# Selection by 16-bit halves and by even and odd columns, with a quarter of the row scatters in the last edge pass

**Trace summary.** The page is one execution under the profiler, slowest core; times in us unless marked ns, Lnnn a source line. Parts: engine busy times, 40 slices in busy tenths (PEclk is TensorE's granted clock), DMA queues, the critical chain, the costliest instruction groups (busy, mean ns, idle before and its releaser), DMA issues. The chain is left out here.

```text
span 4082.6 us, 90481 instructions
## 1 busy us (share of the span) xinstructions
PE 3489.8 (85%) x24452; PEld 3196.2 (78%) x24452; DVE 2850.9 (70%) x8852; ACT 2249.7 (55%) x4527; POOL 2591.5 (63%) x2712
## 2 busy tenths in 40 slices
PE   4999999999999677779989887001999999999998
PEld 3998999999999566668877775001999999999997
DVE  3888999999888676667769998673445445445444
ACT  2677677677777455554446666000555555555554
POOL 4886677777878665555556665776555555555555
PEclk8999999999999899999999999555999999999999
DMA  5987888888665477768878887553111111111110
GB/s 96 178 231 230 275 278 287 273 285 273 213 207 200 150 215 215 210 201 248 243 231 241 262 256 240 170 180 115 44 45 42 50 43 43 50 42 45 47 31 16
DMA packets 525256, 683.94 MB, mean 168 GB/s; under 512 B 100772, under 2 KB 355899, under 8 KB 524767
## 3 DMA queue, kind: packets, MB, share of 16 engines
q1 hardware_dynamic: 427058, 506.24, 40.7%
q0 software_dynamic: 93456, 173.60, 15.1%
q10 hardware_dynamic: 4400, 0.05, 0.1%
HBM read 328.59 MB, written 363.29 MB: 169 GB/s over the span
## 5 line engine op out<-in xcount | busy, mean ns | idle before, releaser
L1799 DVE TENSOR_TENSOR hid_lo<-hid,hid_hi 128x512 fp32r<-128x512 f32 x416 | 287.6, 691 | 586.1 <-ACT hid_hi L1760 586.1
L396 PE MATMUL bank<-w_hi,xt_lo 128*128 128x256 f32 x2352 | 663.8, 282 | 0.0
L395 PE MATMUL bank<-w_lo,xt_hi 128*128 128x256 f32 x2352 | 662.6, 282 | 0.0
L394 PE MATMUL bank<-w_hi,xt_hi 128*128 128x256 f32 x2352 | 662.5, 282 | 0.0
L1756 ACT ACTIVATE hid<-bank,fb_col 128x512 f32<-128x512 f32 x416 | 287.0, 690 | 553.2 <-PE bank L1697 553.2
L1015 POOL DMA_INDIRECT msg<-rows,got_src x392 | 394.5, 1006 | 285.3 <-PE bank L1063 243.6
L1063 PE MATMUL bank<-msg,same 128*128 128x256 f32 x1176 | 382.8, 408 | 157.0 <-DVE msg L1175 118.7
L1711 PE MATMUL bank<-f_hi,hid_hi 128*128 128x256 f32 x1664 | 473.2, 284 | 0.0
L1714 PE MATMUL bank<-f_lo,hid_hi 128*128 128x256 f32 x1664 | 470.9, 283 | 0.0
L1713 PE MATMUL bank<-f_hi,hid_lo 128*128 128x256 f32 x1664 | 470.6, 283 | 0.0
L395 PEld LDWEIGHTS bank<-w_lo,xt_hi 128*128 128x128 f32 x2352 | 446.5, 190 | 26.4
(11 more groups left out here) (290 smaller groups left out, 10634.2 us busy)
## 6 DMA issues: line engine op xcount, KB each, us to landing
rows<-hid SPq DMA_DIRECT2D x392, 256.0 KB
rows<-n SPq DMA_DIRECT2D x196, 256.0 KB
rows<-eo SPq DMA_DIRECT2D x392, 128.0 KB
own<-rows SPq DMA_DIRECT2D x392, 128.0 KB
xin<-in_x_dram SPq DMA_DIRECT2D x195, 256.0 KB, 3.2
out_dram<-xin SPq DMA_DIRECT2D x195, 256.0 KB, 4.2
x_dst<-xd SPq DMA_DIRECT2D x98, 256.0 KB
own<-x_dst SPq DMA_DIRECT2D x196, 128.0 KB
```

The lines of the kernel that those rows point to most:

```text
L394: nc.tensor.matmul(out_ps, hi(k), whi(k), start=False, stop=False, skip_group_check=True)
L395: nc.tensor.matmul(out_ps, hi(k), wlo(k), start=False, stop=False, skip_group_check=True)
L396: last = nc.tensor.matmul(out_ps, lo(k), whi(k), start=False, stop=(k == KC - 1), skip_group_check=True)
L1799: v_.tensor_tensor(hid_lo[:, f % 4, :], hid[:, f % 2, :], hid_hi[:, f % 4, :].bitcast(F32), ALU.subtract).then_inc(hl_done, 1)
```

**Old kernel.**

- measured time, median of 3: 4070.44 us (4068.85 to 4072.03)
- the profiled execution: 4084.46 us, span 4082.6 us
- PE, DVE, ACT, POOL busy: 85%, 70%, 55%, 63% of the span

**Computes.**

```
edge_index = stack([src, dst])                     # 25000 edges, dst ascending
x = x + gnn(layernorm(x), edge_index)              # 50000 x 256: three GCN layers
x = x + ffn(layernorm(x)[None])[0]                 # one batch of 50000 rows

def ffn(x):                                        # s = 50000, k = 25000, kk = k - 1 = 24999
    weights = (x @ wr + br)[..., 0]
    _, idx = top_k(weights, k)
    sel_idx = idx[:, :kk]
    sel = take_along_axis(x, sel_idx[:, :, None])
    h = gelu(sel @ w1 + b1)                        # 256 -> 1024
    y = (h @ w2 + b2) * weights[sel_idx]           # 1024 -> 256
    return zeros_like(x).at[sel_idx].set(y) + x
```

**Change tried.** It does six things. The weights are mapped to integers whose order is that of the floats and split into an upper and a lower half of 16 bits, each exact as a float; the search runs 8 rounds over each half with its candidates in float, so that a round needs three small VectorE operations where it needed eight, and the tie search is the same function. The rounds of MAX8 and MATCH_REPLACE8 work on 294 even and 294 odd columns in turn, 12 rounds each, write straight into the lists, and one round over all 588 columns follows, so the lists keep 25 eights. Every fourth edge tile is scattered to the output by GpSimd in the last edge pass, from `x2`, and is neither stored to `edge_out` nor loaded and scattered in the selection, which keeps 147 scatters. The ring of the selection has 7 buffers in place of 14. The clearing of `ox` is GpSimd's, before its scatters. The low parts of the FFN's weights are made at the start of VectorE's FFN block. The diff, cut to its core; blocks that are only taken out are left out here, since the listing above has them:

```diff
                 def store_edge(v):
-                    sp.wait_ge(fin3_done, v.n + 1)
-                    sp.dma_start(edge_out3[v.n], x2[:, v.at(U), :]).then_inc(OUT_ST[v.at(RING)], 16)
+                    if v.at(RING) != RING - 1:
+                        sp.wait_ge(fin3_done, v.n + 1)
+                        sp.dma_start(edge_out3[v.n], x2[:, v.at(U), :]).then_inc(OUT_ST[v.at(RING)], 16)
...
                 last_visit(sp, [(load_own(2), 0), (load_x, 3), (store_edge, 22)], 22)
-                for s in range(RING):
+                for s in range(RING - 1):
                     sp.wait_ge(OUT_ST[s], 16 * ROUNDS)
...
                     g.tensor_tensor(shift_d[:, cols], minus_d[:, cols], rs_d[:, cols], ALU.mult).then_inc(scd_done, 1)
+                def put(t):
+                    pool.wait_ge(fin3_done, t + 1)
+                    g.indirect_dma_start(out=out, out_offset=bass.IndirectOffsetOnAxis(ap=emit_i[:, t:t + 1], axis=0),
+                                         in_=x2[:, t % U, :], in_offset=None, bounds_check=N - 1,
+                                         oob_is_err=False).then_inc(OUT_ST[t % RING], 16)
...
                     pool.wait_ge(E_ST[s], 32 * ROUNDS)
-                for t in range(ET + 18):
+                for t in range(ET + 24):
                     if t < ET:
                         fetch(2, t)
+                    if t >= 24 and (t - 24) % RING == RING - 1:
+                        put(t - 24)
                     q = (t - 17) // 4
...
                                         ALU.pow).then_inc(pow3_done, 1)
+                pool.wait_ge(OUT_ST[RING - 1], 16 * ROUNDS)
...
-        BASE = K_SEL // (P * 8) + 1
+        BASE = K_SEL // (P * 8) // 2 * 2 + 1
         SPILL = 4
...
-        XO = 14
-        MIDDLE = 126
+        XO = 7
+        STORED = [t for t in range(ET) if t % RING != RING - 1]
+        MIDDLE = 120
         xo = sb("xo", [P, XO, D])
...
+                for i, t in enumerate(STORED):
+                    at_least(sp, XO_ST[i % XO], 16 * (i // XO))
+                    sp.dma_start(xo[:, i % XO, :], edge_out3[t]).then_inc(XO_LD[i % XO], 16)
                 sp.wait_ge(c_w, 1)
...
+                def scatter(i):
+                    pool.wait_ge(XO_LD[i % XO], 16 * (i // XO + 1))
+                    g.indirect_dma_start(out=out, out_offset=bass.IndirectOffsetOnAxis(ap=emit_i[:, STORED[i]:STORED[i] + 1], axis=0),
+                                         in_=xo[:, i % XO, :], in_offset=None, bounds_check=N - 1,
+                                         oob_is_err=False).then_inc(XO_ST[i % XO], 16)
...
                 g.tensor_copy(cand_no[:, :], cand_i[:, :]).then_inc(c_bits, 1)
+                g.memset(ox[:, :, :, :], 0.0)
...
+                for i in range(MIDDLE, len(STORED)):
+                    scatter(i)
                 for s in range(XO):
-                    pool.wait_ge(XO_ST[s], 16 * (ET // XO))
+                    pool.wait_ge(XO_ST[s], 16 * ((len(STORED) + XO - 1 - s) // XO))
...
                 v_.memset(least[:, :], -3.0e38)
...
                 v_.tensor_copy(number[:, :, 0:2], node_i[:, :].rearrange("p (j s) -> p j s", s=2))
...
                                       in_edges[:, :].rearrange("p (j s) -> p j s", s=2), ALU.add))
...
+                v_.tensor_scalar(w_all[:, :], w_all[:, :], br_col[:, 0:1], 0.0, ALU.add, ALU.add)
                 link(v_.tensor_scalar(w_flag[:, :], numbers, float(N), None, ALU.is_gt))
...
+                w_int = w_all[:, :].bitcast(I32)
+                link(v_.tensor_scalar(w_flag[:, :], w_int, 31, -2147483648, ALU.arith_shift_right, ALU.bitwise_or))
+                link(v_.tensor_tensor(w_map[:, :], w_int, w_flag[:, :], ALU.bitwise_xor))
+                v_.tensor_scalar(w_flag[:, :], w_map[:, :], 16, 65535, ALU.logical_shift_right, ALU.bitwise_and)
+                link(v_.tensor_scalar(w_low[:, :], w_map[:, :], 65535, None, ALU.bitwise_and))
+                v_.tensor_copy(upper[:, :], w_flag[:, :])
+                v_.tensor_scalar(lower[:, :], w_low[:, :], 1.0, None, ALU.add)
+                dve.wait_ge(c_bits, 2)
+                link(v_.tensor_tensor(bits[:, :], bits[:, :], shifts[:, :], ALU.logical_shift_left))
+                bit2 = bits[:, :].rearrange("p (d b) -> p d b", b=2)
+                v_.tensor_copy(digits[:, 0:16, 0], bit2[:, :, 1])
+                v_.tensor_copy(digits[:, 0:16, 1], bit2[:, :, 0])
+                v_.memset(digits[:, 16, :], 0)
+                link(v_.tensor_tensor(digits[:, 0:16, 2], bit2[:, :, 0], bit2[:, :, 1], ALU.bitwise_or))
+                link(v_.tensor_copy(digits_f[:, :, :], digits[:, :, :]))
                 digits_f_flat = digits_f[:, :, :].rearrange("p d k -> p (d k)")
...
+                def search(found, first, lowest, values, compare, advance, target, scratch, rounds):
...
+                    v_.memset(found[:, :], lowest)
+                    link(v_.tensor_scalar(tried[:, :], digits_f[:, 16 - rounds, :], lowest, None, ALU.add))
+                    with dve.Fori(0, rounds) as b:
+                        step = b * 3 + count[0]
+                        for k in range(3):
+                            last = v_.tensor_scalar(scratch[k], values, tried[:, k:k + 1], 0.0, compare, ALU.add,
+                                                    accum_out=cnt[:, k:k + 1])
+                        last.then_inc(c_cnt, 1)
+                        v_.tensor_scalar(ahead[:, :], digits_f_flat[:, bass.ds((b + (17 - rounds)) * 3, 3)], found[:, 0:1], None,
+                                         ALU.add).then_inc(c_step, 1)
+                        alone(dve, c_step, step + 1)
+                        alone(dve, c_tot, b + (first + 1))
+                        v_.tensor_scalar(flags[:, :], bank[6][:, 0:3], target, 0.0, advance, ALU.add,
+                                         accum_out=digit[:, 0:1]).then_inc(c_ready, 1)
+                        alone(dve, c_ready, b + (first + 1))
+                        v_.scalar_tensor_tensor(out=tried[:, :], in0=digit[:, 0:1].to_broadcast([P, 3]),
+                                                scalar=digits_f_flat[:, bass.ds((b + (16 - rounds)) * 3, 1)], in1=ahead[:, :],
+                                                op0=ALU.mult, op1=ALU.add).then_inc(c_step, 1)
+                        v_.scalar_tensor_tensor(out=found[:, :], in0=digit[:, 0:1],
+                                                scalar=digits_f_flat[:, bass.ds((b + (16 - rounds)) * 3, 1)], in1=found[:, :],
+                                                op0=ALU.mult, op1=ALU.add).then_inc(c_step, 1)
+                        alone(dve, c_step, step + 3)
+                    count[0] += 3 * rounds
+                plenty = (heavier[:, :], equal[:, :], keys[:, :])
+                search(found_u, 0, 0.0, upper[:, :], ALU.is_ge, ALU.is_ge, float(K_SEL), plenty, 8)
+                v_.tensor_scalar(equal_no[:, :], upper[:, :], found_u[:, 0:1], float(FAR), ALU.is_gt, ALU.mult)
+                link(v_.scalar_tensor_tensor(out=lower[:, :], in0=upper[:, :], scalar=found_u[:, 0:1], in1=lower[:, :],
+                                             op0=ALU.is_equal, op1=ALU.mult))
+                link(v_.tensor_tensor(lower[:, :], lower[:, :], equal_no[:, :], ALU.add))
+                dve.wait_ge(c_meta, 1)
+                v_.reciprocal(rec3[:, :, :], rec3[:, :, :]).then_inc(c_meta, 1)
+                v_.tensor_copy(meta[:, :, :, 0], w_cand[:, :, :]).then_inc(c_w, 1)
+                search(found_l, 8, 1.0, lower[:, :], ALU.is_ge, ALU.is_ge, float(K_SEL), plenty, 8)
+                v_.tensor_scalar(heavier[:, :], lower[:, :], found_l[:, 0:1], 0.0, ALU.is_gt, ALU.add,
+                                 accum_out=cnt[:, 0:1]).then_inc(c_cnt, 1)
+                link(v_.tensor_scalar(equal[:, :], lower[:, :], found_l[:, 0:1], None, ALU.is_equal))
+                link(v_.scalar_tensor_tensor(out=equal_no[:, :], in0=numbers, scalar=-float(FAR), in1=equal[:, :],
+                                             op0=ALU.add, op1=ALU.mult))
                 link(v_.tensor_scalar(equal_no[:, :], equal_no[:, :], float(FAR), None, ALU.add))
                 dve.wait_ge(c_tot, 17)
...
+                v_.tensor_scalar(need[:, :], bank[6][:, 0:1], -1.0, float(K_SEL), ALU.mult, ALU.add).then_inc(c_ready, 1)
+                dve.wait_ge(c_ready, 17)
+                search(upto, 17, 0.0, equal_no[:, :], ALU.is_le, ALU.is_lt, need[:, 0:1],
+                       (keys[:, :], equal[:, :], w_flag_f), NUMBER_DIGITS)
                 link(v_.tensor_scalar(upto_cand[:, 0:1], upto[:, :], 1.0, None, ALU.add))
                 link(v_.tensor_tensor(heavier[:, :], heavier[:, :], equal[:, :], ALU.add))
                 dve.wait_ge(c_bits, 3)
...
+                halves = (slice(0, CAND, 2), slice(1, CAND, 2))
+                for t in range(BASE // 2):
+                    for h in range(2):
+                        if t:
+                            dve.wait_ge(c_take, t * 4 - 1 + h)
```

(95 more changed lines are left out.)

**Outcome.** Run time went down by 1.4%.

The kernel with the change takes 4011.93 us as the median of 4 runs (4009.65 to 4012.72), the kernel before 4069.64 us as the median of 4 in all. The ratio is 0.9861, with a 95% interval of 0.9844 to 0.9878: 57 us less on the same scale, against the 50 us that were forecast.

A forecast was written before the change was run, and what follows sets the result against it. The selection was taken to cost what the later of GpSimd and VectorE takes, with GpSimd ending last. From 4070 us, 62 us saved there and 12 us given back in the edge pass make 4020 us, range 4002 to 4048.

The forecast's parts named there:

- The step that GpSimd ends the selection last, so that the saving is GpSimd's: Selection block: GpSimd ends last before the change; after it VectorE ends near 2720 us, GpSimd's last scatter comes near 2754 us.
- The size of the selection's saving, 62 us forecast: Selection block: ends about 62 us earlier, from 65 us of scatters less some 3 us for clearing ox.
- The 49 scatters: Selection block: taking 49 scatters out saves GpSimd 49 x 1.32 = 65 us.
- The clearing that GpSimd took over: Selection block: GpSimd clears ox before its scatters, which costs some 3 us of its saving.
- VectorE's saving: Selection block: eights fall from 71 to 27 us, search sheds 35 us net of the mapping; VectorE is off the path.
- The 12 us for the edge pass: Last edge pass: the added scatters mostly fit GpSimd's idle time but delay some gathers, giving back 12 us.
- The way to a slower kernel that the forecast named: Edge pass and FFN: scatters paid in full plus one more FFN turn give 4118 us; chance of slower 0.05.
- Its first half: Last edge pass: GpSimd becomes the limit, so 49 x 1.32 us are paid there in full; no chance of its own.
- The second half: FFN: uneven halves leave a longer list, costing one more turn, about 47 us; no chance of its own.
- The ring of 7 buffers: Selection block: slows the remaining scatters only if a buffer takes over 9.2 us to come round; counted as unlikely.

**Why the prediction was right: GpSimd set the end, and VectorE had to get out of its way.**

**The main cause.** The change is 57 us faster because 49 of the 196 indirect scatters left a block where each costs 1.28 us of GpSimd's time, on the path, and TensorE stands still, for an edge pass in which GpSimd had idle time (busy 251 of 387 us before, 290 of 389 after), and because VectorE's own chain in that block became 75 us shorter, so that it did not take over as the last. It takes both parts of the change. With the scatters moved alone the kernel was 23 us faster (ratio 0.9944) and the selection lasted 247.7 us, to VectorE's last instruction. With VectorE's part alone it did not move (1.0005, 0.9994 to 1.0015), since GpSimd ended 97 us behind VectorE. A block with two independent chains costs what the longer one takes: before 278.7 us for GpSimd and 250 for VectorE, after 207.8 and 174.

**The step that GpSimd ends the selection last, so that the saving is GpSimd's, held.** In the kernel after, VectorE's last instruction ends 33.6 us before the block does. But the forecast put it as GpSimd's saving, not VectorE's, and left unsaid that the old VectorE chain would have capped it: of the 71 us of the selection 31 came with the scatters, 4.5 with VectorE's part, and the rest only with both.

**The size of the selection's saving, 62 us forecast, was 70.9.** The 49 scatters were right: 65 us forecast, at 1.32 us each, and 62 measured, since the time from the first scatter's start to the last one's fell by 66.7 us, of which 5.0 were not the scatters' number. Missing were two things that the busy rows do not show. Two scatters were held, for 5.01 and 1.89 us in place of 0.97, while VectorE cleared and subtracted tiles of 128 x 2048, which the change moved elsewhere: 5.0 us. And GpSimd's DRAIN, which its sequencer runs at the block's end, took 3.3 us where it took 7.9. The clearing that GpSimd took over was put at 3 us; it took 1.9 us and delayed the first scatter by 0.3 us only, since before GpSimd had waited 2.25 us there for its first tile.

**VectorE's saving came out near the forecast, in part by luck.** It was forecast as 44 us for the eights (25 rounds of taking the eight largest) and 35 us for the search, and was 75.4 us in all, from 249.6 to 174.2 us of the block. The start of the eights came 31.6 us earlier. The eights themselves fell from 64.4 to 21.0 us, 43.4 us less, where the forecast took 71 - 27: both terms were 6 us too high and the errors cancel. The 71 adds busy times of a copy and a replacement that run partly side by side; the sum of the rows that it goes by is 69. With the old eights put back VectorE ended 40.6 us later, of which 7 us reached the block's end. The clearing and the two subtractions, 6.1 us of work that left this chain, bought VectorE nothing: it now waits about that much longer for the spilled numbers to come back from DRAM, as its lines before and after show:

```profile
2788.34 0.77 DVE L1562 TENSOR_SCALAR_CACHE_REDUCE equal<-keys 128x588 f32<-128x588 f32 x1 [0.82 <-DMA spread<-spill_dram]
...
2708.14 0.19 DVE L1564 TENSOR_SCALAR_CACHE_REDUCE equal<-spread 128x32 f32<-128x32 f32 x1 [7.69 <-DMA spread<-spill_dram]
```

**The 12 us for the edge pass had the right size for the wrong reason.** Measured were 11.3 us, of which 2.7 lay within the pass. The forecast put them down to gathers delayed behind scatters. From the first to the last residual (an addition that VectorE makes once a tile) the pass took 386.2 and 387.0 us in two kernels without scatters in it, 386.5, 386.7 and 388.9 us (the kernel after) in three with 49, and 390.5 us with 46: the gathers hardly minded. Their wait for TensorE to free a buffer shrank instead, as the waits of GpSimd from 2150 to 2540 us before (total, times, longest us)

```profile
POOL msg L1015 <- PE bank L1063: 111.9, 138, 3.8
```

and of GpSimd from 2130 to 2532 us after show:

```profile
POOL msg L1016 <- PE bank L1074: 44.7, 65, 2.8
```

The other 8.6 us came at the end: from the last residual to the next block it took 14.1 us before and 22.7 after, and the same 22.7 in all three kernels with 49 scatters, since GpSimd's drain of 7.3 us now begins when the last scatter has landed and all else is done. With the last three scatters taken back to the selection, and SyncE in GpSimd's place to wait for the others, this tail was 15.8 us.

**The way to a slower kernel that the forecast named was real, but not at 49 scatters.** Its first half was that GpSimd becomes the limit of the edge pass. It does so with 98 scatters in it: the pass then grew by 33 us, and the time stayed where it was (ratio 0.9852) since the selection, by then ended by VectorE, gave 33 back. At 49 the idle time sufficed: the forecast had GpSimd at 31 of 40 us, and it was busy for 28.6. The second half, a longer list of chosen rows because the even and the odd columns hold unequal numbers of them, did not come: the FFN runs the same 26 turns (416 instructions of `hid_lo`, 16 a turn), and its stretch is longer by 2.4 us only, as much as GpSimd's first two lookups take longer beside the two subtractions moved there.

**The ring of 7 buffers** for the scattered tiles does no harm, as forecast: with all 196 scatters in it a step takes 1.30 us, and before, with 14 buffers, 1.32 with the held scatters counted and 1.29 without.

**Open** is what sets the length of the drain. It is the same to a few ns from kernel to kernel with the same program (7322 ns at the end of the edge block in three of them, 5610 at the end of the FFN in all), but was 3.3, 3.6, 7.3, 7.9 and 8.1 us at the end of selections that end alike in a row of scatters (147, 150, 196, 196 and 98 of them), and 2.7 us at the end of the edge block with 98 scatters in it. No run varied it by itself, so the 4.6 us that it gave in the selection are read, not explained.

**What to carry to other kernels.**

Where two engines run independent chains to a barrier, write down both ends and change both: shortening the later one pays only down to the earlier one, and shortening the earlier one pays nothing until then. Work moved into an engine's idle time was nearly free here as long as it fitted (46 to 49 scatters lengthened the pass by 0 to 4 us, 98 by 33 to 36), and the place to look for what it still costs is the end of the block it was moved to, since the last piece of it ends after everything else. Count what a block's end costs an engine, and the long operations of one engine that stretch the DMA issues of another, before pricing a step by its mean.

**What the runs showed of the hardware.**

- An indirect DMA's issue on GpSimd, 0.97 us by itself, took 5.01 us beside a clearing and a subtraction of 128 x 2048 on VectorE, the next one 1.89 us beside the second subtraction, and two others 2.50 and 1.85 us beside two subtractions alone. Each of the four ended 0.84 to 0.90 us after the end of a subtraction. No run had the clearing alone.
- GpSimd's DRAIN at a block's end took 2.7 to 9.3 us when a scatter had been issued shortly before, and ended 4.2 to 9.7 us behind the end of the last one's issue. In the kernel after, no DMA engine moved a packet from 2533 to 2541 us, all through the drain of 7.3 us at the end of the edge block.
- MAX8 took 774 ns over 588 columns and 194 ns over 32; a straight line through the two gives, as an estimate, 467 ns for 294 columns in a row. Over every second of the 588, 294 in all, it took 457 ns, so the step of two cost nothing extra.
